# Expert tiles of 256 rows with 128-row rests, one pipeline of steps, and a re-ordered prologue

**Profiler page.** One profiled execution on the slowest core, in us unless ns is written; L12 is line 12 of the kernel. 1 busy time (PEld: TensorE's weight loads), 2 busy tenths in 40 slices (PEclk: granted clock), 3 DMA queues, 4 the chain that ended last, 5 costly groups with the idle time before them and its releaser, 6 DMA issues.

```text
span 460.2 us, 12345 instructions
## 1 busy us (share of the span) xinstructions
PE 403.7 (88%) x4299; PEld 327.5 (71%) x4299; DVE 284.3 (62%) x1034; ACT 271.4 (59%) x824; POOL 273.6 (59%) x297
## 2 busy tenths in 40 slices
PE   1799999999999999999998759999959999999700
PEld 1466677778777777777775639998848999999700
DVE  2678796788887878888889533446403333333257
ACT  1388777878787878877785413444313444444244
POOL 8743365277797887987746603777774445555500
PEclk9999999999999999999999768999979999999955
DMA  3999999830000000000000183677385777776188
GB/s 79 232 317 412 413 411 335 157 64 22 25 13 28 19 13 27 14 25 26 15 25 20 43 257 114 214 230 236 116 245 177 226 229 226 228 234 206 78 261 292
DMA packets 48154, 72.55 MB, mean 158 GB/s; under 512 B 8053, under 2 KB 32637, under 8 KB 48093
## 3 DMA queue, kind: packets, MB, share of 16 engines
q1 hardware_dynamic: 43549, 62.32, 44.3%
q0 software_dynamic: 4544, 9.45, 5.7%
HBM read 41.83 MB, written 34.66 MB: 166 GB/s over the span
## 4 chain that ended last, share of the span: by engine, by line
PE 74%; DVE 6%; POOL 6%; DMA 5%; issue 3%; ACT 2%; SPq 2%; POOLq 0%; ACTq 0%; DVEq 0%
PE U L747 8%; PE S L769 7%; PE S L635 7%; PE T L747 7%; PE O L769 7%; PE S L645 6%; PE O L675 6%; PE T L653 5%; PE O L685 5%; PE U L653 5%; POOL zs L996 3%; PE E L627 2%; DMA yg<-res 2%; ACT P L841 2%; PE E L616 2%
## 5 line engine op out<-in xcount | busy, mean ns | idle before, releaser
L841 ACT ACTIVATE P<-S,nmax 128x120 f32<-128x120 f32 x512 | 137.1, 413 | 41.0 <-DVE nmax L1137 41.0
L1007 POOL DMA_INDIRECT res<-yo,dpos x78 | 74.7, 957 | 75.8 <-DVE yo L1307 67.3
L1137 DVE TENSOR_REDUCE nmax<-S 128x4 f32<-128x480 f32 x128 | 75.2, 650 | 20.1 <-PE S L645 15.0
L996 POOL DMA_INDIRECT zs<-z,posu x64 | 64.6, 1009 | 36.4 <-PE O L685 15.5
L884 ACT ACTIVATE H<-U,wbuf 128x256 f32<-128x256 f32 x82 | 34.4, 470 | 53.9 <-PE U L747 53.8
L635 PE MATMUL S<-mb_r,I_r 128*128 128x480 f32 x128 | 61.7, 486 | 4.4 <-ACT P L841 3.9
L884 ACT ACTIVATE H<-T,wbuf 128x256 f32<-128x256 f32 x74 | 31.0, 470 | 51.5 <-PE T L747 51.5
L969 POOL TENSOR_SCALAR Kb<-Kt,hm 128x480 f32<-128x480 f32 x32 | 47.3, 1486 | 19.8 <-ACT Kt L868 6.9
L957 POOL TENSOR_SCALAR z<-X,mv,rstd 128x128 f32<-128x128 f32 x64 | 50.4, 793 | 10.9 <-PE O L685 7.1
L747 PE MATMUL U<-zT,wbuf 128*128 128x256 f32 x164 | 45.4, 402 | 1.6 <-ACT H L884 1.6
L747 PE MATMUL T<-zT,wbuf 128*128 128x256 f32 x148 | 39.6, 391 | 7.3 <-DMA wbuf<-wpk 5.2
(11 more groups left out here) (166 smaller groups left out, 693.5 us busy)
## 6 DMA issues: line engine op xcount, KB each, us to landing
wbuf<-wpk SPq DMA_DIRECT2D x39, 578.0 KB
zs<-zero SPq DMA_DIRECT2D x1, 17952.0 KB, 60.4
zin<-zs SPq DMA_DIRECT2D x39, 132.0 KB, 3.4
yg<-res SPq DMA_DIRECT2D x16, 256.0 KB, 3.7
wpk<-in_w SPq DMA_DIRECT2D x1, 2048.0 KB, 56.4
wpk<-in_w SPq DMA_DIRECT2D x8, 256.0 KB, 8.8
out<-X SPq DMA_DIRECT2D x16, 128.0 KB, 3.4
ctx_sb<-in_ctx SPq DMA_DIRECT2D x1, 1440.0 KB, 17.0
```

The source lines that it names most:

```text
L841: ins = nc.scalar.activation(P[:, n % 4, j, :], a[:, j * LK:(j + 1) * LK], ACT.Exp, bias=nmax[:, n % 4, j:j + 1])
L996: nc.gpsimd.indirect_dma_start(out=zs, out_offset=bass.IndirectOffsetOnAxis(ap=posu[:, F, k, i:i + 1], axis=0), in_=z2[:, F % 2, i, :], in ...
L1007: nc.gpsimd.indirect_dma_start(out=res, out_offset=bass.IndirectOffsetOnAxis(ap=dpos[:, n % NDP, h:h + 1], axis=0), in_=yo[:, n % NYO, h, ...
L1137: v.tensor_reduce(nmax[:, n % 4, :], Sb[n % NHG][:, 0:HG * LK].rearrange("p (j k) -> p j k", j=HG), AX_X, ALU.max, negate=True).then_inc(m ...
```

**Timings so far.**

| | before |
|---|---|
| median of 3 runs | 464.79 us |
| profiled execution | 462.04 us |
| its span | 460.2 us |
| TensorE matmul busy | 403.7 us (88%) |
| VectorE, ScalarE, GpSimd busy | 62%, 59%, 59% |
| mean granted TensorE clock | 0.951 |
| chain that ended last: PE, DVE, POOL, DMA | 74%, 6%, 6%, 5% |

**Computes.**

```python
x = x + tanh(g_x) * xattn(layernorm(x), ctx, ctx, mask)       # 16 heads of 8, 120 keys
x = x + tanh(g_f) * ffn(layernorm(x))
# xattn: softmax(q k^T / sqrt(8)) v, then @ Wo.T + bo
# ffn, with x_flat of 4096 tokens:
scores = x_flat @ gate_w + gate_b                              # 8 experts
topk_vals, topk_idx = top_k(scores, 2); topk_probs = softmax(topk_vals)
h = relu(einsum('td,edf->etf', x_flat, w1) + b1[:, None, :])   # 512 hidden
y = einsum('etf,efd->etd', h, w2) + b2[:, None, :]
out = einsum('te,etd->td', combine_w, y)
```

**Patch.** Three things are changed. (1) The experts' rows are cut into 16 tiles of 256 (phase one), 15 of 256 and 9 of 128 (phase two); a tile of 128 is one step with all four chunks of the hidden width. Two of the small ones follow every third large one. (2) All steps are one sequence; the last steps of phase one and the first of phase two overlap, and rounds 33 to 37 carry 3, 3, 2, 2, 2 steps in place of 4 each. The last group's second normalisation stands one round earlier. (3) In the prologue each early load has its own semaphore, z of the first group and three of the four masked key copies move from GpSimd to VectorE, the first scores go ahead of the value product, and the output bias and the tanh gates are made in round 0.

```diff
+HS = 128
+SINGLES = NE + 1
+PAIRED = ((2 * NG * TOK + NE * (HS - 1)) // HS - SINGLES + 1) // 2
+NTB = [FULL, PAIRED - FULL, SINGLES]
+UNIT = [TS, TS, HS]
...
-SUBS = [2 * TH * (n + 1) for n in NTB]
-DRAIN_PAIRS = {32: 4, 33: 4, 34: 4, 35: 4, 36: 4, 37: 4}
+DRAIN_PAIRS = {32: 4, 33: 3, 34: 3, 35: 2, 36: 2, 37: 2}
+def tile_order():
+
+    run = -(-NTB[1] // ((SINGLES + 1) // 2))
+    order, single = [(0, i) for i in range(NTB[0])], 0
+    for i in range(NTB[1]):
+        order.append((1, i))
+        if i % run == run - 1:
+            pair = range(single, min(single + 2, SINGLES))
+            order += [(2, c) for c in pair]
+            single += len(pair)
+    return order + [(2, c) for c in range(single, SINGLES)]
+
+SUBS = 2 * (NH2 + TH)
...
-LATE = B + 1
+LATE = B
...
@@ sync queue @@
-            sp.dma_start(X[:, 0:GB, :], x[0:GB].rearrange("b q d -> q b d")).then_inc(in_first, 16)
-            sp.dma_start(I[:], ident).then_inc(in_first, 16)
+            sp.dma_start(X[:, 0:GB, :], x[0:GB].rearrange("b q d -> q b d")).then_inc(in_begin, 16)
+            sp.dma_start(I[:], ident).then_inc(in_id, 16)
...
+            for n in range(NT):
+                ahead = NTB[0] if ROUND_OF.get(2 * HALF0[n + 1] - 1, NEVER) <= GB * (LAST[1] + 1) + 1 else NT
+                while z_next < min(n + NZ, ahead) or w_next < min(n + NW, ahead):
+                    if z_next < min(n + NZ, ahead):
+                        load_z(z_next)
+                        z_next += 1
+                    if w_next < min(n + NW, ahead):
+                        load_w(w_next)
+                        w_next += 1
...
@@ TensorE @@
-                for c in range(CA):
-                    h = i % TH * CA + c
-                    last = mm(u_bank(a)[:, c * TS:(c + 1) * TS], wbuf[:, n % NW, h * 128:(h + 1) * 128],
-                              zT[:, n % 2, :], start=True, stop=True)
+                rows = zT[:, a // 2 % 2, :] if halves(n) == TH else zt_part(a)
+                w = halves(n) * HS
+                for c, h in enumerate(chunks(a)):
+                    last = mm(u_bank(a)[:, c * w:(c + 1) * w], wbuf[:, n % NW, h * 128:(h + 1) * 128],
+                              rows, start=True, stop=True)
...
+            pe.wait_ge(in_id, 16)
+            c_entry(0)
             pe.wait_ge(in_first, N_FIRST)
-            c_entry(0)
             k_entry(0)
             z_entry(0)
+            pe.wait_ge(prep_dve, 5)
+            add_mask(0)
+            add_mask(1)
             q_entry(0)
+            add_mask(2)
+            add_mask(3)
+            scores(0)
+            pe.wait_ge(in_wv, 16)
             v_entry(0)
...
@@ GpSimd @@
-                    if p == 2:
+                    if p == (2 if G > NG else 1):
                         rows(G - 1)
...
@@ VectorE, prologue @@
+            dve.wait_ge(rstd1_done, 2)
+            for i in range(GB):
+                ins = v.tensor_scalar(z1[:, i, :], batch_x(0, i), mv1[:, 0, i, 0:1], rstd1[:, 0, 1, i:i + 1], ALU.subtract, ALU.mult)
+            ins.then_inc(z1_done, 1)
...
+            freed(dve, "K", 0)
+            for j in range(1, HG):
+                ins = v.tensor_scalar(Kb[:, 0, j, :], Kt[:], hm[:, j:j + 1], None, ALU.mult)
+            ins.then_inc(kb_first, 1)
```

More of the change, by code:

```diff
@@ L48 @@
 FULL = (2 * SB[0] * TOK - NE * (TS - 1)) // TS
-NTB = [FULL, max((2 * NG * TOK + NE * (TS - 1)) // TS - FULL, (2 * SB[1] * TOK + 2 * NE * (TS - 1)) // TS)]
-N0 = [sum(NTB[:b]) for b in range(NB + 1)]
+HS = 128
[3 more added lines that the diff above has]
+UNIT = [TS, TS, HS]
+NPH = len(NTB)
 NTM = max(NTB)
@@ L83 @@
 LEAD = TH + 1
-OPENING = ((-2, (0, 1)), (-1, (2,))) if TH == 2 else ((-1, (0, 1)),)
-SUBS = [2 * TH * (n + 1) for n in NTB]
+OPENING = ((-2, (0, 1)), (-1, (2,)))
 CA = NC // TH
 PAIRS = 4
-DRAIN_PAIRS = {32: 4, 33: 4, 34: 4, 35: 4, 36: 4, 37: 4}
+DRAIN_PAIRS = {32: 4, 33: 3, 34: 3, 35: 2, 36: 2, 37: 2}
 NEVER = 10 ** 6
-def round_plan():
[L94 to L102, removed]
+def tile_order():
[8 more added lines that the diff above has]
+    return order + [(2, c) for c in range(single, SINGLES)]
@@ new lines, with halves @@
+TILES = tile_order()
+NT = len(TILES)
+def halves(n):
+    return UNIT[TILES[n][0]] // HS
+HALF = [(n, r) for n in range(NT) for r in range(halves(n))]
+NH2 = len(HALF)
+HALF0 = [HALF.index((n, 0)) for n in range(NT)] + [NH2]
+SUBS = 2 * (NH2 + TH)
+def round_plan():
+    subs, pre, k, j = {}, None, GB * (LAST[0] + 1) + 4, 0
+    if k < NR:
+        pre = k
+    while j < SUBS and k < NR:
+        n = 2 * DRAIN_PAIRS.get(k, PAIRS)
+        subs[k] = list(range(j, min(j + n, SUBS)))
+        j, k = j + n, k + 1
@@ L103, in round_plan @@
     return subs, pre
 PLAN, PRE = round_plan()
-ROUND_OF = {key: k for k, keys in PLAN.items() for key in keys}
-PLANNED = [sum(1 for key in ROUND_OF if key[0] == b) for b in range(NB)]
+ROUND_OF = {j: k for k, js in PLAN.items() for j in js}
+PLANNED = len(ROUND_OF)
 FIRST_SUB = min(PLAN, default=B)
 LAST_U = min(NHG * (FIRST_SUB - 1) + 1, NHG * B - 1)
-STEPS = [(b, i) for b in range(NB) for i in [o[0] for o in OPENING] + list(range(SUBS[b] // 2))]
-STEP = {key: m for m, key in enumerate(STEPS)}
@@ L114, with rows_in @@
-LATE = B + 1
+STEPS = [o[0] for o in OPENING] + list(range(SUBS // 2))
+STEP = {i: m for m, i in enumerate(STEPS)}
+LATE = B
 LATE_ROUND = B
-def rows_in(b, i):
+def rows_in(i):
     if i < 0:
         return dict(OPENING)[i]
-    return (i + LEAD,) if i + LEAD < TH * NTB[b] else ()
+    return (i + LEAD,) if i + LEAD < NH2 else ()
 def rows_out(i):
     return i - TH if i >= TH else None
-ZT_THROUGH = [sum(1 for key in STEPS[:m + 1] if rows_in(*key)) for m in range(len(STEPS))]
-YO_THROUGH = [sum(1 for key in STEPS[:m + 1] if rows_out(key[1]) is not None) for m in range(len(STEPS))]
@@ L132, with chunks @@
-STEP_OF_ROWS = {(b, q): m for m, (b, i) in enumerate(STEPS) for q in rows_in(b, i)}
-def step_round(b, i):
+def chunks(i):
+    n, r = HALF[i]
+    each = NC // halves(n)
+    return range(r * each, (r + 1) * each)
+ZT_THROUGH = [sum(1 for i in STEPS[:m + 1] if rows_in(i)) for m in range(len(STEPS))]
+YO_THROUGH = [sum(1 for i in STEPS[:m + 1] if rows_out(i) is not None) for m in range(len(STEPS))]
+H_THROUGH = [sum(len(chunks(i)) for i in range(a + 1)) for a in range(NH2)]
+STEP_OF_ROWS = {q: m for m, i in enumerate(STEPS) for q in rows_in(i)}
@@ L137, in step_round @@
+def step_round(i):
     if i < 0:
[L138 to L143, removed]
+        return NEVER if PRE is None else PRE
+    return ROUND_OF.get(2 * i + 1, NEVER)
+LATE_STEP = min(m for m, i in enumerate(STEPS) if step_round(i) >= LATE_ROUND)
@@ L146, in late_step @@
+LATE_U = min(i for i in range(NH2) if ROUND_OF.get(2 * i, NEVER) >= LATE)
 def late_step(m):
@@ L347, in build @@
         used = sb("used", [128, NE + 1])
-        first = sb("first", [128, NB])
+        first = sb("first", [128, NPH])
         tend = sb("tend", [128, NE, NE])
@@ L488, in y_bank, with sent, stored, table_ready @@
             return Sb[0] if late_step(m) else Ob
-        def stored(eng, tiles):
+        def sent(r, n):
+            return 16 * sum(halves(m) for m in range(r, n, NYO))
+        def stored(eng):
             for r in range(NYO):
-                wait(eng, y_out[r], 16 * TH * ((tiles - r + NYO - 1) // NYO))
+                wait(eng, y_out[r], sent(r, NT))
+        def table_ready(eng, ph):
+            eng.wait_ge(table_step, NTAB * (ph + 1))
+        def zt_part(q):
+            return zT[:, q // 2 % 2, q % 2 * HS:q % 2 * HS + HS]
+        def h_part(q):
+            return slice(q % 2 * HS, q % 2 * HS + HS)
         def unit_x(u):
@@ L567, in _ @@
             w_next = z_next = 0
[L568 to L580, removed]
+            for n in range(NT):
[7 more added lines that the diff above has]
+                        w_next += 1
+            stored(sp)
             for u in range(NU):
@@ L732, in _, with first_product @@
                        "Z2": z2_entry, "GATE": gate_entry, "RANK": rank_entry}
-            def first_product(b, i):
-                n, a = N0[b] + i // TH, TH * N0[b] + i
+            def first_product(a):
+                n, r = HALF[a]
                 pe.wait_ge(w_in[n % NW], 16 * (n // NW + 1))
-                pe.wait_ge(zt_done, ZT_THROUGH[STEP_OF_ROWS[b, TH * (i // TH) + TH - 1]])
+                pe.wait_ge(zt_done, ZT_THROUGH[STEP_OF_ROWS[HALF0[n + 1] - 1]])
                 before = prior(a, late_u)
                 if before is not None:
-                    pe.wait_ge(h_done, CA * (before + 1))
-                if a == 0:
+                    pe.wait_ge(h_done, H_THROUGH[before])
+                if a == next(i for i in range(NH2) if not late_u(i)):
                     copied(pe, LAST_U)
@@ L806, in round_ @@
                         entries[second[0]](second[1])
+                if k == 0:
+                    pe.wait_ge(prep_dve, 16)
+                    pe.wait_ge(b2t_done, 1)
```

(81 more changed lines are left out.)

264 lines of the change are left out of this document (142 added, 122 removed).

**Outcome.** Change in run time: -1.0%.

The changed kernel takes 460.25 us (median of 4 runs, 458.55 to 460.86) beside 464.84 us before (median of 4, 463.8 to 465.64). The ratio is 0.9897, 95% interval 0.9864 to 0.9929. It is faster by 4.6 us, about 1%, where 25.8 us were forecast, and the time lies outside the range of 432 to 449 us. The profiled execution took 460.19 us with a span of 458.4 us. The profiled execution of before (462.04 us) was 2.8 us under the median of its kernel, so the two spans show less of the difference than the medians do.

A forecast was written before the change was run, and what follows sets the result against it. The prediction took the expert phase to be bound by TensorE, which stands still in it almost only once. It summed 464.8 - 13.1 - 7.5 - 6 + 1 = 439 us, range 432 to 449.

The forecast's parts named there:

- 1 us together: Second phase and thin late rounds: more weight loads per step plus exposed latency of the last group's routing cost 1 us.
- hole between the phases: Between expert phases: an earlier last scatter hides 5.2 us of standing and 2.3 us of slow clock, 7.5 us gained.
- loads that no longer hide: Second phase: 24 loads of 4.43 us in series take 106 us instead of 73, kernel 472 us; slower had 0.03.
- The seven steps: Expert phase on TensorE: 78 steps become 71, seven fewer at 1.87 us each, 13.1 us gained.
- The prologue: Kernel start: first scores 6 to 8 us earlier, part given back in round 0, 6 us gained.

**Why the prediction was wrong.**

The direction was right and the size was not: 4.6 us were gained, 25.8 forecast. The main cause is a term of the sum that was set far too small. To a weight load of 578 KB for every small tile, 24 in 39 steps where it was 23 in 46, the prediction gave, together with the latency that the thin late rounds expose, "1 us together". That the loads would stay hidden behind the steps is the step that failed. In the trace after the change TensorE waited 12.1 us for weights, seven times, where it had waited 5.2 us once. With five weight buffers in place of four, and nothing else changed, the kernel took 442.7 us, with six 442.9 us, and no such wait was left. So the ring of four buffers cost the changed kernel 17.4 us. Not all of that is the small tiles' doing: with large tiles alone in the same pipeline the deeper ring brought 5.7 us by the medians (3.7 by the ratios), on two chips and with 2.2 us of such waits; why it brought more than those waits was not settled.

**How a small tile empties the ring.** A tile of 256 rows is two steps of TensorE, one of 128 rows is one step, and both load the same weights. A load may start when the tile four places back is finished, which is two steps after its own last first products. With large tiles alone the three tiles between are six steps; four of them are still ahead when the load is released, 4 x 1.87 = 7.5 us. With two small tiles among the three, two steps are ahead, 3.7 us. One such load was released at 370.3 us, when 3.1 us of those were left, and landed at 376.2, 5.9 us later, 5.17 of them from the issue to the landing. TensorE waited 2.8 us. Six of the seven waits came at the first or second large tile behind a pair of small ones, where two steps are ahead; the seventh is the hole between the phases. The prediction looked at the mean rate of loads and at their price in series (4.43 us each); it should have looked at the least time between a load's release and its use.

**It was not the transfer rate.** The prediction named loads that no longer hide as the way to a slower kernel, and priced them as loads in series. With six buffers the queues moved 282 GB/s from 360 to 380 us (229 before the edit) with TensorE busy for all 20 us. Nor was it the joined phases: the same pipeline with 39 large tiles and four buffers took 459.0 us and waited 2.2 us for weights.

**A wait can cost more than itself.** The two longest waits for weights, 2.8 and 3.2 us, were each followed by first products of 2.07 us, which take 0.87 at the full clock; the granted clock from 360 to 380 us was 0.91, and 1.00 with six buffers. At the first of the two, 2.07 us of first and 1.39 us of second products stand where 0.87 and 0.89 do at the full clock, 1.7 us more; the same count over the other restart gives 3.1 us. With 1.3 us for the five other starts (1.13 us each) and the 12.1 us of waiting that is 18.2 us, beside 17.4 us measured. The length of a wait alone does not settle it: 3.2 us of standing ahead of 312.7 us, for VectorE's table, were followed by first products of 1.10 us and a granted clock of 1.00 from 310 to 320 us; with six buffers 3.6 us at the same place were followed by 0.83. The Trainium skill (TensorE: Matmul & The Clock Gate, "HAM oscillation — how this bites in real kernels") describes waits for DMA between groups of matmuls that put TensorE back to its low clock; the trace agrees for these two waits, and the other five for weights (0.3 to 1.8 us) had first products of 1.13 us.

**The seven steps** (13.1 us forecast) were nearly right. With a ring that hides the loads, 39 large tiles took 453.3 us and the new tiling 442.7 us on the same chip: 10.6 us. A comparison across two chips gives 11.9 us by the ratios. TensorE's busy time fell by 10.9 us. The two traces, 452.1 and 440.2 us long, differ by 11.9 us. Of what is missing to 13.1, TensorE's wait for VectorE's table takes 0.7 us (3.2 us, where it was 2.5), and the way from the last product to the end another 0.6 (25.6 us, where it was 24.9). A step of a small tile is no cheaper than half a large one (1.90 us beside 1.87). With four buffers all of it was lost: 460.25 us with the small tiles, 459.0 without.

**The hole between the phases** (7.5 us forecast, with the scatter that ends it brought forward by fewer steps in the late rounds). Its size was about right: with six buffers the kernel before lost this wait alone and took 457.9 us, 6.1 us less. The mechanism was right too, for the changed kernel waited 1.8 us there in place of 5.2, at full clock. But it was not free. The thin rounds that bring the last scatter forward leave TensorE to wait 1.1 us for the last group's rows, 2.0 us for its counts, and 3.2 us (1.8 before) while VectorE makes the table ahead of the copy that the next step needs. That is 4.5 us more than before, and the prediction had them in its "1 us together". With four steps in every late round the kernel took 463.0 us; the new deal is worth about 2.8 us. With 4, 3, 4, 2, 3, 4 steps and six buffers the first two waits went and the kernel took 439.15 us.

**The prologue** (6 us forecast). Laid alone on the kernel before it gave 2.9 us by the medians, 3.8 by the ratio (0.9918, interval 0.9886 to 0.9949). The first scores came 4.7 us earlier, at 15.4 in place of 20.1 us, where 6 to 8 us had been forecast for them. The second scores were still 3.7 us ahead and the third only 1.8. Between them VectorE had a postponed constant and the statistics of two groups (23.4 to 26.3 us) ahead of the row maxima. With six buffers, taking one group's statistics out of that place changed nothing at the end (440.7 us with and without). Nor did moving GpSimd's fills so that the first scores came at 13.4 us (439.4 us, beside 439.15). The row maxima then still waited for VectorE's set-up until 17.35 us. TensorE stood for 3.5 us and went on at the low clock, granted 0.66 from 16 to 26 us.

What lead was left ran into another wait. Where the experts start, TensorE waits for rows that GpSimd scatters. With the new prologue alone it waited 6.3 us there, where it had waited 3.9, and the last of those rows came at 269.6 us, before at 269.4. So the traces show no lead at that point. The execution profiled before was 2.8 us faster than its kernel's median, and where the 2.9 us were gained stays open.

On one chip the steps add up so: 463.99 us before, 457.9 with six buffers (6.1 us for the hole), 453.3 with the new pipeline and prologue as well (4.6 us, 2.9 of them the prologue's if it brings there what it brought alone), 442.7 with the small tiles and five buffers (10.6 us). That is 21.3 us, where the three gains forecast come to 26.6. The forecast of 439 us is near what the changed kernel takes when its loads are hidden, 442.7 us; with four buffers all of this gain but 4.6 us was lost.

**What to carry to other kernels.**

When tiles get smaller but the data that each one loads does not, count the ring anew. Take the least work between a buffer's release and its next use, over the worst run of tiles, and hold it against the landing time under load; the mean rate of loads does not show this, and one more buffer may be all that is missing. Here that buffer was worth nearly four times what the change itself gained. Price the thinning of a pipeline by what the chain behind it needs per round, and before moving work off one engine in a prologue, look at the next place where the engines wait for each other: a lead that ends in a wait is no gain.

**What the runs showed of the hardware.**

VectorE's instructions can stand until a fill on GpSimd is over. Scaling a 128 x 128 tile took 0.19 us before the change, 1.52 us in the changed kernel, where GpSimd was filling 120 x 2560 elements (2.22 us), and 0.22 us with the fill moved away. With the fills behind the key copies, a cast of 128 x 32 took 1.83 us and one of 128 x 128 took 2.21 us, each to the end of a fill; the former took 0.12 us with no fill beside it. Not every instruction stands: beside the same fills a reciprocal (0.16 us) and VectorE's own fill of 128 x 128 (0.17 us) took what they take without, and four statistics instructions, the first of which began 0.4 us before the end of a fill, took 0.87 us together, as elsewhere. Arithmetic on data in PSUM (the row maxima, 0.65 us each on average in both kernels) was not seen against a fill. The Trainium skill (GPSIMD Engine Reference, "Key points") says that GpSimd shares its SBUF interfaces with VectorE and that some VectorE instructions contend with it; the traces agree, and show that a small one can take 8 to 15 times as long.

The weight loads of 578 KB that stood on the chain of waits took 3.8 to 5.5 us from issue to landing (4.43 in the hole before the change; the median over all of them was 4.0 after it), and 0.7 us more lay between the release and the issue of the one at 371.1 us. The bytes over the rate give less: at the 282 GB/s moved from 360 to 380 us with six buffers, 578 KB would take 2.1 us, an estimate.

A wait of TensorE did not lower its clock by its length alone: 2.8 us were followed by first products of 2.07 us, and 3.2 us elsewhere in the same trace by 1.10.
